# The slot table ahead of W2's column means in an attention and mixture-of-experts block

**Trace summary.** One profiled execution on the slowest core, in us unless ns is written; L12 is line 12 of the kernel. 1 busy time (PEld: TensorE's weight loads), 2 busy tenths in 40 slices (PEclk: granted clock), 3 DMA queues, 4 the chain that ended last, 5 costly groups with the idle time before them and its releaser, 6 DMA issues. The chain is left out here.

```text
span 214.4 us, 4478 instructions
## 1 busy us (share of the span) xinstructions
PE 158.9 (74%) x1180; PEld 141.4 (66%) x1180; DVE 153.3 (72%) x628; ACT 128.3 (60%) x383; POOL 101.7 (47%) x118
## 2 busy tenths in 40 slices
PE   0699999796996059199999999999999899800000
PEld 0377888596984024088999999999999899700000
DVE  0589989694859100953998998999989898950890
ACT  3335565424499972038887887888778788622610
POOL 4032034500180000677777777777777776350640
PEclk9999999998599755559999999999999999965555
DMA  5997396500097000284455655575555542105931
GB/s 195 312 251 207 77 275 156 166 22 0 0 110 89 0 0 0 64 266 148 151 154 153 179 169 155 165 179 155 159 179 152 157 157 83 37 24 152 295 103 49
DMA packets 26193, 28.66 MB, mean 134 GB/s; under 512 B 2609, under 2 KB 18257, under 8 KB 26170
## 3 DMA queue, kind: packets, MB, share of 16 engines
q1 hardware_dynamic: 21562, 22.22, 35.9%
q0 software_dynamic: 4608, 6.17, 12.6%
HBM read 23.71 MB, written 5.72 MB: 137 GB/s over the span
## 5 line engine op out<-in xcount | busy, mean ns | idle before, releaser
L431 POOL DMA_INDIRECT HF<-hrows,token x39 | 38.1, 977 | 34.7 <-DVE token L876 23.2
L434 POOL DMA_INDIRECT results<-AD,into x39 | 39.4, 1009 | 17.1 <-DVE AD L948 8.5
L1198 PEld LDWEIGHTS ps<-QK,w1s 128*128 128x128 f32 x312 | 42.3, 198 | 2.1 <-ACT QK L580 0.6
L1198 PE MATMUL ps<-QK,w1s 128*128 128x128 f32 x312 | 42.9, 282 | 0.0
L1207 PE MATMUL ps<-w2x,QK 128*128 x312 | 41.5, 275 | 0.0
L1207 PEld LDWEIGHTS ps<-w2x,QK 128*128 128x128 f32 x312 | 38.2, 192 | 0.0
L586 ACT ACTIVATE QK<-ps 128x512 f32<-128x512 f32 x39 | 23.3, 597 | 11.7 <-PE ps L1198 11.4
L600 ACT ACTIVATE QK<-QK 128x512 f32<-128x512 f32 x39 | 24.4, 626 | 0.1
L918 DVE TENSOR_TENSOR QK<-QK 128x256 f32<-128x256 f32 x39 | 16.3, 419 | 2.1 <-ACT QK L600 2.1
L1187 PE MATMUL ps<-cst,HF 128*128 128x128 f32 x39 | 12.4, 318 | 6.4 <-DMA HF<-hrows,token 4.7
L903 DVE BATCH_NORM_STATS2 yst<-TTx 128x6 f32<-128x128 f32 x39 | 11.5, 294 | 6.2 <-ACT TTx L590 2.2
(11 more groups left out here) (183 smaller groups left out, 326.6 us busy)
## 6 DMA issues: line engine op xcount, KB each, us to landing
w1s<-W SPq DMA_DIRECT2D x39, 256.0 KB
QK<-results SPq DMA_DIRECT2D x8, 256.0 KB, 4.9
MB<-modrows SPq DMA_DIRECT2D x3, 512.0 KB, 7.3
X<-x SPq DMA_DIRECT2D x4, 256.0 KB, 8.0
hrows<-modrows SPq DMA_DIRECT2D x1, 1024.0 KB
hrows<-H POOLq DMA_DIRECT2D x4, 256.0 KB, 5.3
out<-xn SPq DMA_DIRECT2D x8, 128.0 KB, 1.8
cst<-const SPq DMA_DIRECT2D x1, 979.0 KB, 8.5
```

The costliest lines, as they stand in the source:

```text
L431: gp.indirect_dma_start(XG[:, t % UX, :], None, hrows, bass.IndirectOffsetOnAxis(token[:, t:t + 1], 0)).then_inc(s_xg[t % UX], 16)
L434: gp.indirect_dma_start(results, bass.IndirectOffsetOnAxis(into[:, t:t + 1], 0), yo[:, t % U, :], None).then_inc(s_res[t % U], 16)
L1198: ins = mm(ps[:, t % 2, c * P:(c + 1) * P], w1s[:, t % WS, c * P:(c + 1) * P], xT[:, t % 2, :], start=False, stop=c == FC - 1, skip_group_ ...
```

**Starting point.**

| what | value |
|---|---|
| median of three runs | 215.95 us |
| the profiled execution's own time | 216.23 us |
| its span in the profile | 214.4 us |
| TensorE busy | 158.9 us (74%) |
| VectorE busy | 153.3 us (72%) |
| ScalarE busy | 128.3 us (60%) |
| GpSimd busy | 101.7 us (47%) |
| mean granted TensorE clock | 0.869 |

**Reference program.**

```python
logits = xt @ Wr + br
probs, idx = jax.lax.top_k(softmax(logits), 2)
probs = probs / probs.sum(axis=-1, keepdims=True)
h = jnp.einsum('td,edf->etf', xt, W1) + b1[:, None, :]        # F = 512
h = _layernorm(jax.nn.relu(h), g1, be1)
y = jnp.einsum('etf,efd->etd', h, W2) + b2[:, None, :]        # D = 128
y = _layernorm(jax.nn.relu(y), g2, be2)
gate = (jax.nn.one_hot(idx, E) * probs[..., None]).sum(axis=1)
out = jnp.einsum('te,etd->td', gate, y)
```

**Patch.** TensorE's order becomes: W2's rows of experts 4 and 5 during the attention stage and of expert 6 ahead of the places, then the places and the other experts' rows, the slot table, and behind it the column means and bias rows. Some matmuls whose result nothing reads (`keep_clock`) are issued around and within the slot table. W2 is loaded into a buffer of its own (`w2r`) and scaled from there into `w2x`, so scaling waits for W2 only, and three experts are scaled before the second norm. ScalarE calls one square root behind the attention's exponentials. The gates' exponential and VectorE's gates stand behind the loop, and `into` behind the subtraction of the means. `EL` is 1 instead of 8. VectorE's `divide` is split.

```diff
-EL = 8
+EL = 1
...
-        w2 = w2x[:, :, 0:D]
+        w2r = sb("w2r", [P, E * FC, D])
...
             def scale_w2(n):
                 e = W2_ORDER[n]
-                ac.wait_ge(be_mm, n + 1)
+                ac.wait_ge(s_w2, 16)
                 for i in range(e * FC, (e + 1) * FC):
-                    last = a(w2x[:, i, 0:D], w2x[:, i, 0:D], ACT.Copy, scale=g1c[:, i:i + 1])
+                    last = a(w2x[:, i, 0:D], w2r[:, i, :], ACT.Copy, scale=g1c[:, i:i + 1])
...
+            ac.wait_ge(exped, B)
+            a(warm[:, :], eps[:, :], ACT.Sqrt)
+            for n in range(3):
+                scale_w2(n)
             turned(0)
             turned(1)
             std_second(0)
             turned(2)
+            turned(3)
             std_second(1)
-            turned(3)
             for g in range(G):
                 scaled_rows(g)
-            scale_w2(0)
-            scale_w2(1)
+            scale_w2(3)
+            scale_w2(4)
+            be_rows(1)
+            scale_w2(5)
...
-            for n in range(2, E):
-                if n == E // 2:
-                    be_rows(1)
-                scale_w2(n)
             be_rows(0)
-            ac.wait_ge(lg_in, 1)
-            a(ed[:, :], dm[:, :], ACT.Exp).then_inc(lg_ex, 1)
+            scale_w2(6)
+            scale_w2(7)
...
+            def keep_clock(n, bank):
+
+                for _ in range(n):
+                    mm(ps[:, bank, :].rearrange("p (a c) -> p a c", a=4), onesb[:, :],
+                       onesb[:, :].rearrange("p (a c) -> p a c", a=1).broadcast_to([P, 4, P]), start=True, stop=True)
...
                         ins = one(JA[n // AJ], stop=n == len(JV) - 1)
+                        if n < len(JV) - AJ:
+                            keep_clock(2, 7)
...
+            be1_w2(4)
             above_zero()
-            be1_w2(4)
+            be1_w2(5)
...
+            be1_w2(6)
             places()
-            for e in W2_ORDER[1:]:
+            for e in W2_ORDER[3:]:
                 be1_w2(e)
+            pe.wait_ge(h2_ok, G)
+            keep_clock(4, 7)
+            slot_table()
             column_means()
             bias_rows()
-            slot_table()
```

More of the change, by code:

```diff
@@ L337, in _ @@
             sp.dma_start(brb[:, :], br.rearrange("(a n) -> a n", a=1).broadcast_to([P, E])).then_inc(s_br, 16)
-            sp.dma_start(w2, W2.rearrange("e (c p) d -> p (e c) d", p=P)).then_inc(s_w2, 16)
+            sp.dma_start(w2r[:, :, :], W2.rearrange("e (c p) d -> p (e c) d", p=P)).then_inc(s_w2, 16)
             sp.wait_ge(mod_rows, 1)
@@ L440, in _ @@
                 gather(t)
-            gp.wait_ge(token_ok, 2)
+            gp.wait_ge(token_ok, 3)
             for t in range(NS):
@@ L625, in _ @@
                     roots(t - 1)
+            ac.wait_ge(lg_in, 1)
+            a(ed[:, :], dm[:, :], ACT.Exp).then_inc(lg_ex, 1)
             ac.wait_ge(gates_ok, 1)
@@ L726, in overflow, with inverse_sums, divide @@
                 v.tensor_scalar(ovf[:, 1:2], ovf[:, 0:1], 0.0, None, ALU.is_gt).then_inc(ovf_in, 1)
[L728 to L732, removed]
+            def inverse_sums(h):
+                ve.wait_ge(exped, (h + 1) * BH)
+                me.then(v.reciprocal(rZ[:, h * BH:(h + 1) * BH], Z[:, h * BH:(h + 1) * BH]))
+            def divide(b0, b1_):
                 ve.wait_ge(s_modr[0], 16)
-                ve.wait_ge(m_mm, h + 1)
+                ve.wait_ge(m_mm, b0 // BH + 1)
                 for b in range(b0, b1_):
-                    v.scalar_tensor_tensor(MM[:, b, :], ps[:, h, (b % 4) * D:(b % 4 + 1) * D], rZ[:, b:b + 1],
+                    v.scalar_tensor_tensor(MM[:, b, :], ps[:, b // BH, (b % 4) * D:(b % 4 + 1) * D], rZ[:, b:b + 1],
                                            MB[:, b, 0, :], ALU.mult, ALU.mult).then_inc(m_ok, 1)
@@ L837, in _ @@
             corr_max(6)
-            divide(0)
+            inverse_sums(0)
+            divide(0, 2)
             overflow()
+            divide(2, 4)
             sort_rest()
-            divide(1)
+            inverse_sums(1)
+            divide(4, 8)
             second_stats(0)
@@ L877, in _ @@
             me.mark(v.tensor_scalar(tw[:, 0, :], slot, 0.0, float(T), ALU.is_gt, ALU.mult))
[L878 to L881, removed]
+            v.scalar_tensor_tensor(tw[:, 1, :], slot, 0.0, spare, ALU.is_equal, ALU.mult).then_inc(token_ok, 1)
             me.then(v.scalar_tensor_tensor(nt[:, 1, :], nti[:, :], float(P), nt[:, 0, :], ALU.mult, ALU.add))
@@ L894, in _ @@
                                 .broadcast_to([P, FC, D]), ALU.subtract).then_inc(w2_ok, 1)
[L896 to L899, removed]
+            ve.wait_ge(dve, me.n)
+            ve.wait_ge(token_ok, 2)
+            me.then(v.tensor_tensor(tw[:, 2, :], token[:, :], tw[:, 0, :], ALU.add))
+            v.tensor_tensor(into[:, :], tw[:, 2, :], tw[:, 1, :], ALU.add).then_inc(token_ok, 1)
             def stats_out(t):
@@ L979, in final @@
                                 ALU.add).then_inc(f_out, 1)
+            ve.wait_ge(lg_ex, 1)
+            me.then(v.tensor_scalar(e1[:, :], ed[:, :], 1.0, None, ALU.add))
+            me.then(v.reciprocal(gate[:, 0, :], e1[:, :]))
+            v.tensor_tensor(gate[:, 1, :], ed[:, :], gate[:, 0, :], ALU.mult).then_inc(gates_ok, 1)
             for b in range(B):
@@ L1057, in be1_w2 @@
                     ins = mm(ps[0:2, 2 + e // 4, (e % 4) * D:(e % 4 + 1) * D], pb[:, B_G1 + i:B_BE1 + i + 1:E * FC],
-                             w2x[:, i, 0:D], start=c == 0, stop=c == FC - 1)
+                             w2r[:, i, :], start=c == 0, stop=c == FC - 1)
                 ins.then_inc(be_mm, 1)
```

**Forecast.** The order of TensorE's work between routing and the tile loop, not its amount, was taken to set the time. With the attention stage and loop near 0, 215.95 - 15.4 = 200.5 us, range 197.5 to 204.5.

**Effect.** The kernel now needs 10.4% less time.

The changed kernel takes 193.7 us in the median of four runs (192.71 to 195.86) against 216.09 us for the kernel before; the ratio is 0.896, with a 95% interval of 0.886 to 0.905. The forecast was 200.5 us with a range of 197.5 to 204.5, so the gain of 22.4 us is larger than the 15.5 us that were expected. The profiled execution took 195.86 us, the longest of the four, and the profiled one of before 216.23 us; the spans are 193.9 and 214.4 us. So the two profiles show 20.5 us of the gain.

The account below looks back on a forecast made before the run.

Parts of the forecast that it names:

- main term: Between routing and tile loop: slot table first brings tokens 13.9 us earlier, first output from 96.4 to about 81, 15.4 us.
- ScalarE's share of the rows: Slot table: scaled rows end at 61.7, three experts' scaling and one copy give 65.9, eight rows end the table at 71.6.
- W2 was to stand without its means at about 80.5: Ahead of the loop: experts 6 and 7 scaled by 75, means 2 to 4 us behind the slot table, subtraction 4.85 us.
- busy TensorE was to run the first hidden layers at full clock: Before the first output: busy TensorE should avoid half clock in the first hidden layers, 1.05 us instead of 2.05.
- the attention stage, "+0 to -0.5": Attention stage: early square root table takes out 1.3 us, expert 6's row eats about 0.9 of it; +0 to -0.5.
- the loop, "near 0 in sum": Tile loop: one register load per tile costs an eighth of about 0.5 us, mostly hidden; between -2 and +3, near 0.
- "2 to 4 us" for the means: Behind the slot table: W2's column means follow it by 2 to 4 us.
- The way to the other side: Tile loop: each load costs 0.5 us however few registers, 39 tiles lose 19.9 us, 218.4 us; slower by over 1% 0.02.

**Why the forecast had the main term right and the sum wrong.**

**The main cause.** TensorE's queue held the slot table behind W2's column means, and these behind ScalarE's scaling of W2. With the table first and three experts' W2 scaled early from a buffer of its own, the time from the expert counts to the first output of the loop fell from 35.05 to 19.87 us, 15.2 us of the 20.5 us between the two profiles. Both parts are needed. With the order alone the kernel took 209.3 us instead of 216, since the means then waited for ScalarE until 78.2 us. With the old order in the otherwise changed kernel (without the filling matmuls) it took 204.1 us instead of 197.0, and the stretch was 27.1 us long instead of 21.5. Order and staging together, with the gates' exponential behind the loop but without the filling matmuls, the early table load and the single registers, gave 200.3 us: 15.7 of the 22.4 us. Of these, 13.9 us lie in that stretch of the profile and 1.65 in the loop.

**Where the forecast fell short.** It forecast 15.4 us of gain and 22.4 were measured. The attention stage gave 2.5 us and the loop 2.8 us that the sum had at about nothing; these are the two steps that failed, told below. The remaining 1.9 us lie between the 20.5 us of the two profiles and the medians, as the profiled execution of the changed kernel was its longest.

**The main term was forecast well, partly by luck.** It had the first output 15.4 us earlier, from the tokens 13.9 us earlier plus 1.5 us from the rest. Counted from the expert counts, the tokens came 14.7 us earlier and the rest gave 0.5, so 15.2. The tokens of the kernel before, for comparison:

```profile
86.19 0.18 DVE L876 TENSOR_SCALAR token<-toki 128x39 uint32<-128x39 uint32 x1
```

Three steps inside it missed. ScalarE's share of the rows was to set the end of the table, at 71.6 us; in the profile VectorE's did (68.38 against ScalarE's 67.47), as ScalarE had ended the scaled token rows at 58.2 and not at 61.7. Some 2.5 us of that is the shorter attention stage. W2 was to stand without its means at about 80.5 and to set the first output; it stood at 75.5, as ScalarE had scaled the last two experts by 70.3 and not by 75, and the first output followed the gathers and the two hidden layers, 9.7 us behind the tokens against 10.2 before. And busy TensorE was to run the first hidden layers at full clock; they took 1.92 and 1.72 us against 1.05. The granted clock fell to 0.83 already while TensorE worked on the bias rows, between 71 and 72 us, stood at 0.50 from 72 to 78 and was back at 1.0 only after 79; why it fell there no run shows. So the first output hung on the tokens and the gathers, and W2's chain had 3.1 us to spare.

**The step that failed first: the attention stage, "+0 to -0.5".** The forecast took the table load as 1.3 us and gave 0.9 of it back for expert 6's row. In the profile the stretch became 2.5 us shorter, and with only the load put back at its old place the kernel took 198.2 us instead of 193.7. The load lies on the path: in that kernel VectorE waited 1.32 us for the square root and TensorE stood idle for 1.00 us ahead of the last turn. What was overlooked is what follows. The experts' rows, 32 matmuls with the same shapes in every kernel, took 6.0 to 6.5 us in the four profiles with the late load, where the granted clock stood at 0.5 as they began, and 3.8 to 6.6 in the four with the early one. With full clock the stretch is 15.0 us long, with the late load 19 to 20.7. So the early load makes the full clock possible and not certain: in one of its four profiles the rows took 6.64 us and the stretch 18.1. The other moves in that stage (the turns, the split of the division, the rows of W2) did not shorten it by themselves: with all of them and a late load it took 19.3 and 20.7 us, against 19.0 before. Row 6 of W2 did cost its 1.0 us in between, but TensorE was ahead of where it had been by more than that.

The Trainium skill, page "ScalarE: Activation LUTs", section "What ACT_TABLE_LOAD costs", gives about 1283 ns for the load and as much again and a little more for a drain, 2.66 us in all. The load's length agrees (1.28 us in every kernel). The drain does not show here: in the kernel with the late load the copy ahead ended at 47.92 us, the load began at 47.94 and the square root at 49.23. The measurement decides: a switch of tables cost this path 1.3 us.

**The second step that failed: the loop, "near 0 in sum".** It became 2.8 us shorter (94.74 to 91.95). The forecast weighed the register loads between -2 and +3. With eight registers loaded at a time the kernel took 197.1 us instead of 193.7, and its loop in the profile 1.3 us longer; a single register's load stopped TensorE nowhere. The other 1.4 us was missed altogether. The forecast looked at the gates' exponential only where it was to go, behind the loop, and took it as free there; it did not look at what it had cost. It ran ahead of the loop before, so that the loop's first square root had to load its table again. The timeline of ScalarE in the kernel before:

```profile
98.37 1.28 ACT L610 ACT_TABLE_LOAD   x1
99.67 0.29 ACT L610 ACTIVATE sdd<-mvv,eps 128x1 f32<-128x1 f32 x1
```

VectorE waited 1.19 us for that square root, and TensorE's second period of the loop was 3.04 us long instead of 2.29 (101.90 - 98.86 of the first matmuls of W2). With the exponential behind the loop and eight registers the loop took 93.1 and 93.3 us in two kernels, against 94.7 in the two with the exponential ahead of it. No run moved the exponential alone: 0.75 us of that difference is the longer period, and TensorE's stops for the registers, which add up to 1.6 us before and to 1.1 with eight registers in the changed kernel, are most of the rest. Behind the loop the exponential does fall into the wait for the results: its load starts at 170.23, the gates are ready at 172.67, and the first results are scaled from 176.46 on.

**A part that the forecast priced nowhere.** The filling matmuls keep the clock at 1.0 through the slot table. Without them it fell to 0.55 between 68 and 70 us, at the end of the table; the column means took 3.78 us instead of 1.98 and the kernel 197.0 us instead of 193.7; 1.8 us of it lies between tokens and first output. The forecast's "2 to 4 us" for the means spans both clocks, and no term of it belongs to the matmuls that choose between them.

**The way to the other side did not come.** It was that a load costs its 0.5 us however few registers it fills, which would have made 218.4 us. With one register per load the profile shows no wait of TensorE between 84 and 165 us.

**What stays open.** The profile shows 1.3 us of the 3.4 us that eight registers at a time cost. The three small parts (the filling matmuls, the single registers, the early table load) do not add up: together 6.6 us, one by one 3.3, 3.4 and 4.5. And neither the move of the exponential nor the split of the division or the order of the turns was taken back alone.

**What to carry to other kernels.**

When an engine works through its queue in order, ask of each block who waits for its result and what it waits for itself, and put the block that others wait for ahead of one that still waits; then price the chain that comes to stand right behind, since the order alone gave 6.7 us of the 15.7 that order, an early feeder and the moved exponential gave together. Once both are right, ask again which chain ends last: with the order alone it was W2's, with both it was that of the tokens and the gathers. Before calling a function of ScalarE off the path, look at which table the next one on the path needs: here a table load of 1.28 us came back at that one. A short idle time of TensorE ahead of dense matmuls can cost more than itself (a wait of 1.3 us was worth 4.5 here), so price the matmuls behind it at both clocks.

**What the runs showed of the hardware.**

The clock of TensorE in one and the same stage differed from run to run of nearly the same program. The kernels after, without filling, and with eight registers have the same instructions up to the experts' rows, and these took 5.34, 6.64 and 3.82 us, while TensorE was busy without a break ahead of them (5.00 of 5.00 us between 45 and 50 us in all three, at a granted clock of 1.0). In the first two the clock fell to 0.6 between 51 and 52 us, in the third it stayed at 1.0. That is 2.8 us on the path that none of the edits explains, and it is of the size of the measured ranges. The Trainium skill, page "TensorE: Matmul & The Clock Gate", section "Part 1: The HAM clock gate", tells of such a scatter at a kernel's start. Here it shows in the middle of a kernel. The timelines of the three kernels, in that order:

```profile
51.38 5.34 PE L1125 MATMUL ps<-MB,X 128*128 128x128 f32 x32
```

```profile
52.05 6.64 PE L1125 MATMUL ps<-MB,X 128*128 128x128 f32 x32
```

```profile
50.83 3.82 PE L1125 MATMUL ps<-MB,X 128*128 128x128 f32 x32
```

Loads of a single slot's number into each engine's register per tile cost nothing visible in the profile, although TensorE and VectorE are busy for 95% and 90% of the loop; a load of eight stopped TensorE by 0.2 to 0.8 us.
